# An input buffer for x beside the buffer of its sums, in a two-layer graph kernel

## What was changed

A second pair of buffers `xin{b}` takes the input. The statistics and the normalisation ahead of layer 0 read it, and the residual of layer 1 adds it and writes the sum to `x{b}`. The input of the next pair is loaded behind the residual of layer 1, half by half. The residual of layer 3 works in place on `x{b}` and is stored from there, so the normalisation of the next x waits for the residual in place of the store, and the residual of layer 1 waits for the store of the pair before. The scratch for dynamic DMA is set to 1024 bytes.

```diff
+        xin = [sb(f"xin{b}", [P, NT, D]) for b in range(2)]
         xs = [sb(f"x{b}", [P, NT, D]) for b in range(2)]
...
-                sp.dma_start(xs[b][:, HALVES[h], :], rows[:, HALVES[h], :]).then_inc(x_in[b][h].sem, 16)
+                sp.dma_start(xin[b][:, HALVES[h], :], rows[:, HALVES[h], :]).then_inc(x_in[b][h].sem, 16)
...
+                if s == "R" and l == 1 and not last:
+                    for h, tiles in enumerate(HALVES):
+                        sp.wait_ge(resid_done.sem, resid_done.at(it, (b, l, tiles.stop - 1)))
+                        load_x(b, it + 1, h)
                 if s == "R" and l == LAYERS - 1:
...
-                        sp.dma_start(rows[:, tiles, :], n[:, tiles, :]).then_inc(stored[b].sem, 16)
-                        if not last:
-                            load_x(b, it + 1, h)
+                        sp.dma_start(rows[:, tiles, :], xs[b][:, tiles, :]).then_inc(stored[b].sem, 16)
...
-                        act.wait_ge(stored[b].sem, stored[b].at(it - b, "o"))
+                        act.wait_ge(resid_done.sem, resid_done.at(it - b, (b, LAYERS - 1, NT - 1)))
+                src = xin[b] if ph == 0 else xs[b]
                 for t in range(NT):
-                    act.activation(n[:, t, :], xs[b][:, t, :], ACT.Identity, bias=xvec["off"][:, b, ph, t:t + 1],
+                    act.activation(n[:, t, :], src[:, t, :], ACT.Identity, bias=xvec["off"][:, b, ph, t:t + 1],
...
-                        act.wait_ge(stored[0].sem, stored[0].at(it, "o"))
+                        act.wait_ge(resid_done.sem, resid_done.at(it, (0, 3, NT - 1)))
...
-                dve.bn_stats(stats[:, t, :], xs[b][:, t, :]).then_inc(xstats_done.sem, 1)
+                dve.bn_stats(stats[:, t, :], (xin if ph == 0 else xs)[b][:, t, :]).then_inc(xstats_done.sem, 1)
...
+                        if l == 1 and t == 0:
+                            dve.wait_ge(stored[b].sem, stored[b].at(it - 1, "o"))
                         dve.wait_ge(affine_done.sem, affine_done.at(it, (b, l, t)))
-                        dst = xs[b] if l == 1 else n
-                        dve.scalar_tensor_tensor(out=dst[:, t, :], in0=n[:, t, :], scalar=0.0, in1=xs[b][:, t, :],
+                        dve.scalar_tensor_tensor(out=xs[b][:, t, :], in0=n[:, t, :], scalar=0.0, in1=(xin if l == 1 else xs)[b][:, t, :],
                                                  op0=ALU.max, op1=ALU.add).then_inc(resid_done.sem, 1)
...
-    nc = _bacc.Bacc("TRN2", target_bir_lowering=False, num_devices=1)
+    nc = _bacc.Bacc("TRN2", target_bir_lowering=False, num_devices=1, dynamic_dma_scratch_size=1024)
```

## What the kernel has to compute

```python
h = jnp.maximum(_layernorm(x, axis=-1), 0.0)
x = x + _L0_gnn_ref(h, adj, ...)      # layers 0 and 1: softmax attention
h = jnp.maximum(_layernorm(x, axis=-1), 0.0)
x = x + _L1_gnn_ref(h, adj, ...)      # layers 2 and 3: exp attention, left and right scores
return x
# a layer of the first block
u = jnp.einsum('bid,bjd->bij', h, h) / temper
delta = jax.nn.softmax(u, axis=-1) * adjacency_matrix
attn = delta / (jnp.sum(delta, axis=-1, keepdims=True) + 1e-10)
ctx = (attn * upper) @ hl + diag_a[..., None] * hs + (attn * lower) @ hr
h = relu((ctx - mean) / jnp.sqrt(var + LN_EPS) * g + beta)
```

## Baseline

| | |
|---|---|
| time, median of 3 runs | 2727.66 us (2727.33 to 2727.73) |
| the profiled execution's own time | 2726.34 us |
| its span in the trace | 2724.6 us |
| TensorE matmul busy | 2563.4 us, 94% |
| VectorE busy | 1890.5 us, 69% |
| ScalarE busy | 1171.8 us, 43% |
| GpSimd busy | 1485.7 us, 55% |
| granted TensorE clock, mean | 0.983 of full speed |
| DMA, 690 to 730 us (border of pairs 2 and 3) | 5.98 MB |
| DMA of the whole span | 139.94 MB, mean 51 GB/s |
| x load, 384 KB, x32 | 4.7 us median to landing |
| store, 384 KB, x32 | 3.2 us median to landing |

### Profiler output for the unedited kernel

How to read it: one execution, slowest core, us unless ns; L and a number is a source line. 1 busy time by engine, 2 the same in 40 slices (tenths; PEclk the granted TensorE clock), 3 DMA queues, 4 the chain that set the end, 5 groups by cost and what they waited for, 6 DMA issues and landing times.

```text
span 2724.6 us, 43464 instructions
## 1 busy us (share of the span) xinstructions
PE 2563.4 (94%) x14496; PEld 2413.6 (89%) x14496; DVE 1890.5 (69%) x4324; ACT 1171.8 (43%) x2116; POOL 1485.7 (55%) x1485
## 2 busy tenths in 40 slices
PE   7999989999899998999989999899998999999997
PEld 7989879899898998989989899898998989989896
DVE  4786767857678576785667856678576785677756
ACT  3434444444434443444434444334443344443443
POOL 4565455654456544565545655456554565555645
PEclk9999999999999999999999999999999999999999
DMA  4110121111211012110221101211012110121111
GB/s 152 36 35 21 64 97 36 36 30 59 92 36 36 30 64 88 36 36 30 64 88 36 36 30 64 88 36 36 30 64 88 36 36 30 64 89 33 35 30 33
DMA packets 88579, 139.94 MB, mean 51 GB/s; under 512 B 4848, under 2 KB 71920, under 8 KB 88304
## 3 DMA queue, kind: packets, MB, share of 16 engines
q1 hardware_dynamic: 88304, 136.60, 15.6%
HBM read 124.00 MB, written 12.58 MB: 50 GB/s over the span
## 4 chain that ended last, share of the span: by engine, by line
PE 71%; DVE 16%; issue 7%; ACT 3%; POOL 3%; DVEq 1%; ACTq 0%; POOLq 0%
PE bank L425 67%; PE bank L467 3%; DVE biased L716 2%; DVE n L950 2%; DVE e L816 2%; DVE stats L735 1%; DVE x L955 1%; DVE rmax L749 1%; ACT n L698 1%; DVE n L955 1%; DVE diag_scratch L759 1%; ACT whi L575 1%; POOL linlo L980 1%; PE bank L526 1%; ACT n L592 1%
## 5 line engine op out<-in xcount | busy, mean ns | idle before, releaser
L425 PE MATMUL bank<-whi,hThi 128*128 128x384 f32 x1536 | 523.3, 341 | 28.6 <-DVE biased L716 15.6
L425 PE MATMUL bank<-wlo,hThi 128*128 128x384 f32 x1536 | 517.1, 337 | 0.0
L425 PE MATMUL bank<-whi,hTlo 128*128 128x384 f32 x1536 | 516.8, 336 | 0.0
L980 POOL TENSOR_TENSOR vlo<-biased,vhi 128x384 fp32r<-128x384 f32 x256 | 254.9, 998 | 284.1 <-ACT vhi L580 283.4
L999 POOL TENSOR_TENSOR hTlo<-hTf,hThi 128x512 fp32r<-128x512 f32 x192 | 251.8, 1321 | 195.6 <-DVE hThi L788 195.6
L425 PEld LDWEIGHTS bank<-whi,hThi 128*128 128x128 f32 x1536 | 288.7, 188 | 39.5 <-DVE biased L716 22.4
L425 PEld LDWEIGHTS bank<-wlo,hThi 128*128 128x128 f32 x1536 | 288.8, 188 | 1.3
L425 PEld LDWEIGHTS bank<-whi,hTlo 128*128 128x128 f32 x1536 | 288.4, 188 | 0.0
L425 PE MATMUL bank<-hThi,vhi 128*128 128x256 f32 (+2 forms) x768 | 255.9, 333 | 27.5 <-issue 22.1
L975 POOL TENSOR_TENSOR wlo<-wraw,whi 128x1152 fp32r<-128x1152 f32 x99 | 262.5, 2683 | 8.3 <-ACT whi L575 8.3
L1042 POOL TENSOR_TENSOR e<-e,lower 128x128 f32<-128x128 f32 x128 | 92.4, 722 | 317.1 <-DVE e L848 317.1
(11 more groups left out here) (127 smaller groups left out, 6476.0 us busy)
## 6 DMA issues: line engine op xcount, KB each, us to landing
adjT<-in_adj_t_dram SPq DMA_DIRECT2D x16, 1024.0 KB, 8.0
adj<-in_adj_dram SPq DMA_DIRECT2D x16, 1024.0 KB, 10.3
x<-in_x_dram SPq DMA_DIRECT2D x32, 384.0 KB, 4.7
out_dram<-n SPq DMA_DIRECT2D x32, 384.0 KB, 3.2
wraw<-in_L_gnn_Wl_dram SPq DMA_DIRECT2D x17, 576.0 KB, 5.9
wraw<-in_L_gnn_Wr_dram SPq DMA_DIRECT2D x17, 576.0 KB, 4.7
wraw<-in_L_gnn_Ws_dram SPq DMA_DIRECT2D x17, 576.0 KB, 4.1
wraw<-in_L_gnn_W_left_dram SPq DMA_DIRECT2D x16, 576.0 KB, 4.9
```

The costliest lines, as they stand in the source:

```text
L425: ins = pe.matmul(dst, a, c, start=(k == 0), stop=(k == total - 1))
L980: pool.tensor_tensor(dst, biased[:, biased_done.index[(b, l, i)] % RING, :], hi.bitcast(F32), ALU.subtract).then_inc(vlo_done.sem, 1)
```

## Measured

About level: a run takes 0.3% more time than it did.

| | before | changed |
|---|---|---|
| time, median | 2727.73 us (2726.27 to 2729.62, 7 runs) | 2735.64 us (2733.50 to 2740.02, 7 runs) |
| ratio to before | | 1.003, 95% interval 1.002 to 1.004 |
| span of the profiled execution | 2724.6 us | 2733.9 us |
| VectorE busy | 1890.5 us | 1891.1 us |
| TensorE matmul busy | 2563.4 us | 2566.4 us |

The change makes the kernel slower by 8 us, 0.3%. No engine has more work to speak of, so the time is in waits. The first two fences show the waits of the changed kernel over the whole span (waiter, releaser, us in total, times, longest), and what the x statistics waited for (us, times), as in the earlier trace rows.

A forecast was written before the change was run, and what follows sets the result against it. The prediction took VectorE and what hangs on it to bound the kernel at pair borders. Shorter instruction fetches were to save 0.9 us at each of six borders, 5.4 us, giving 2722.3 us, range 2713 to 2729.

The forecast's parts named there:

- No engine waits for x or for the store at the border: At the start and pair borders: x statistics waited for an x load once, 4.4 us; ScalarE's store wait does not show.
- VectorE sets the end of the border: At the border TensorE waits 68.0 us in 8 waits behind VectorE's chain; a microsecond gained there arrives almost whole.
- The two pauses for which the profile shows no releaser: VectorE at the loop's jump back: 14.5 us and 20.2 us, six times each, read as instruction fetches sharing DMA engines.
- Less traffic at the border means shorter fetches: Two 384 KB x loads leave each border for the pair's middle: 0.9 us less of 5.99 us, six times, 5.4 us.
- The strongest way to the other side: Earlier adjacency loads meet the second fetch; mid-pair x loads delay about a microsecond, eight times: some 2735 us; slower 0.10.

## Review

### Why the prediction was wrong

The forecast was 2722.3 us, in a range of 2713 to 2729; the changed kernel took 2735.6 us, against 2727.7 before.

The main cause of the outcome: the loop jumps back at six of the borders between two pairs, and VectorE then waits twice for instructions, at the jump and again some seven instructions later. The change took two x loads out of SyncE's queue ahead of the adjacency loads of the next pair, so that these were issued 0.92 us after the last residual in place of 2.20 us, in the mean. That is just when the second fetch is due, and its pause grew from 20.2 to 26.2 us over six borders, 5.9 of the 9.3 us between the two profiled executions. When only the issue of those loads, and of what follows them, was put off to 3.2 us after the residual, the pause was 9.5 us and the kernel took 2723.0 us; when 16 tiny instructions ahead of the loop moved the place of the second fetch, that pause was gone and the kernel took 2708.2 us with the change and 2708.2 us without it.

Point by point:

- No engine waits for x or for the store at the border, so the buffer by itself brings nothing. Right: with the buffers, the residual in place and the store from there kept, and only the x loads put back, the kernel took 2728.2 us against 2728.7 for the kernel before; written out without a loop, the two layouts took 2694.2 and 2695.8 us.
- VectorE sets the end of the border, so its time there reaches the end almost whole. Right where pauses are taken away: 26.2 us of them gave back 27.4 us (2735.6 to 2708.2), and 39.9 us gave 41.5 us (2735.6 to 2694.2). Where the second pause was only shortened, by 16.7 us, 12.6 us came back (2723.0 us).
- The two pauses for which the profile shows no releaser are fetches of instructions that share the DMA engines with the loads. Right in kind, and shown: both vanish when there is no jump, the second moves with the length of the program and grows with traffic, and each second pause ends some 1.8 us after one 8 KB packet of an instruction queue has started. The first hardly reacts to traffic: 14.5 us before, 13.8 us changed, 15.0 us with the adjacency put off.
- Less traffic at the border means shorter fetches, 0.9 us less of the 5.99 us per border. This is the step that failed, in its sign. The prediction noted that adjacency, gains and weights follow "about half a microsecond earlier", and still counted bytes. The move was 1.28 us in the mean, because the store of the second half had also stood behind an x issue of up to 1.26 us; and what a fetch meets is the traffic of its own moment, not the sum of the border. Measured per border: first pause 0.1 us less, second 1.0 us more, together 0.9 us more.
- The strongest way to the other side, some 2735 us, named the earlier adjacency loads and a cost of x in the middle of the pair. Its time came out by luck. It was added up from a microsecond, eight times, for delays in the middle of the pair; and with extra x loads there and the second pause taken away the kernel took 2710.0 us, 1.8 us from the 2708.2 us of the kernels without the extra loads. The part that holds, the earlier adjacency loads, had no price in it, though the rows of SyncE could have given one.
- A term the prediction did not have: at a border TensorE waits about 8 us, its granted clock falls to the lower level and stays there for 6.83 or 10.24 us, and the pair behind a long stretch took 0.6 to 2.8 us more than one behind a short stretch of the same kernel, in the mean. The stretches at half clock grew from 94.4 to 104.5 us, and the pairs outside the pauses took 3.7 us longer. That idleness lowers the clock was shown by filling the wait with matmuls, which held it at 1.00. That the change itself makes the long stretches more frequent is not shown: TensorE's wait is 8.2 us long in both kernels, and with the adjacency loads put off, where the second pause is shortest, six of seven stretches were long, against four of seven in the changed kernel and two before.

Left open: what lies ahead of VectorE's fetch. Its packet starts late, and nearly always takes 0.31 to 0.42 us once started, so the pause grows ahead of the packet and not in it; the busy share of the DMA engines in the second pause between pairs 2 and 3 was 1.00 in the changed kernel, and 0.22 with the adjacency loads put off. The Trainium skill (DMA: Bandwidth & Descriptors, Queues, rings and completion order) says that a DMA engine takes turns between the queues it has work for; no run here shows what stood ahead of the fetch. Open too is what decides between a short and a long stretch at half clock.

### What to carry to other kernels

Before moving a transfer out of a busy moment, write down when every other transfer behind it in the queue will then be issued, and what runs at that moment; taking one away brings the next ones forward. In a loop, look for idle time without a releaser ("issue") at the jump and a few instructions behind it: its cost can depend on where the loop's head lies in the program, so a handful of padding instructions, later loads, or no loop at all is worth a try before any change of buffers. Where TensorE has a regular wait, look at the granted clock behind it; work whose result is thrown away can pay if it lies wholly inside the wait.

### What was not expected of the hardware

- The pause for the second fetch was 1.53 to 1.83 us with the adjacency loads put off, and 2.62 to 5.79 us beside them; the first was 2.0 to 2.9 us in every kernel with a loop. The second always ended 1.76 to 2.21 us after the start of one 8 KB instruction packet.
- Sixteen memsets of one column at the start of one engine's program took 27 us off a 2736 us kernel.
- A TensorE wait of 6.6 to 8.3 us at a border brought 6.83 or 10.24 us at half clock, which began inside the wait and went on for 2.7 to 6.0 us when matmuls ran again; waits of the same length brought either. Written out without a loop, pairs behind a long stretch took 333.5 to 333.8 us and pairs behind a short one 330.9 to 331.3. Extra matmuls in that wait, 32 at each border, took half-clock stretches from 104.5 to 43.7 us.
